# A tile's rank product moved four units behind its logits, the sinks set once, three casts folded away

## The edit

The rank product of tile q goes from step 10+4q to 14+4q, with `count` and `pick` on VectorE and the scatters on GpSimd behind it; `mark` goes to step 9+4q, right behind the search for the four best (`find`). `hot` and `chosen` get two buffers. Each of the four `prob` buffers gets one more column, which holds the sinks of one kv head, copied once ahead of the loop; the mask writes one column further right, and the exponent reads there and writes one place left of where it reads. `idx8` is kept per tile and compared directly as unsigned integers; the sums write `chosen` in bf16 and `slot` in int32 with no casts after them.

```diff
-    def chooses(st):
-        q, k = divmod(st - 9, 4)
-        return (q if k == 0 ...), (q if k == 1 ...)
+    def marks(st):
+        q, k = divmod(st - 9, 4)
+        return q if k == 0 ...
+    def counts(st):
+        q, k = divmod(st - 14, 4)
+        return q if k == 0 ...
...
                         if counted is not None:
-                            pe.wait_ge(s["chosen_bf_ready"], counted + 1)
-                            pe.matmul(m.ps[:, PT_A, 0:E], m.before_bf[:], m.chosen_bf[:], ...)
+                            pe.wait_ge(s["chosen_ready"], counted + 1)
+                            pe.matmul(m.ps[:, PT_A, 0:E], m.before_bf[:], m.chosen[:, counted % 2, :], ...)
...
-                        nc.vector.tensor_copy(m.prob[:, u % 4, :, W:W + 1], m.nsink[...])      # in mask(u)
-                            nc.vector.tensor_tensor_reduce(out=m.prob[:, u % 4, j, w0:W], ...)
+                            nc.vector.tensor_tensor_reduce(out=m.prob[:, u % 4, j, 1 + w0:1 + W], ...)
...
+                    for g in range(KV):                                                        # ahead of the loop
+                        nc.vector.tensor_copy(m.prob[:, g, :, W + 1:W + 2], m.nsink[...])
...
-                        nc.vector.tensor_copy(m.idxf[:, q, :], m.idx8[:, 0:TOPK])
-                        nc.vector.tensor_tensor(m.hot[:], bc(m.idxf[:, q, :, None], ...), ..., ALU.is_equal)
+                        nc.vector.tensor_tensor(m.hot[:, q % 2, :, :], bc(m.idx8[:, q, 0:TOPK, None], ...), ..., ALU.is_equal)
-                        nc.vector.tensor_reduce(m.chosen[:], m.hot[:]..., AXX, ALU.add)
-                        nc.vector.tensor_copy(m.chosen_bf[:], m.chosen[:])
+                            nc.vector.tensor_reduce(m.chosen[:, q % 2, :], m.hot[:, q % 2, :, :]..., AXX, ALU.add)
...
-                        nc.vector.tensor_reduce(m.slotf[:], m.picked[:], AXX, ALU.add)
-                        nc.vector.tensor_copy(m.slot[:, q, :], m.slotf[:])
+                            nc.vector.tensor_reduce(m.slot[:, q, :], m.picked[:], AXX, ALU.add)
...
-                            nc.scalar.activation(m.prob[:, u % 4, j, w0:W + 1], m.prob[:, u % 4, j, w0:W + 1], ACT.Exp, ...)
+                            nc.scalar.activation(m.prob[:, u % 4, j, w0:W + 1], m.prob[:, u % 4, j, 1 + w0:W + 2], ACT.Exp, ...)
...
-                        sent, choice = divmod(st - 11, 4)                                      # GpSimd's scatters
+                        sent, choice = divmod(st - 15, 4)
```

More of the change, by code:

```diff
@@ L543, in attention @@
              "proj_done x2_ready x2_sq ms_ready r3_ready x2T_done x2Ts_ready gate_done gate_ready kept "
-             "top_ready idx_ready idxf_ready hot_ready chosen_ready chosen_bf_ready rank_done slots_ready carry_ready picked_ready slotf_ready slot_ready biased_0 biased_1")
+             "top_ready idx_ready hot_ready chosen_ready rank_done slots_ready carry_ready picked_ready slot_ready biased_0 biased_1")
     PT_A, PT_B, YP, PREP_BANK = 4, 5, 6, 7
@@ L565, in attention @@
     END = U + 12
-    def chooses(st):
+    def marks(st):
         q, k = divmod(st - 9, 4)
-        return (q if k == 0 and 0 <= q < ROWS * TB else None), (q if k == 1 and 0 <= q < ROWS * TB else None)
+        return q if k == 0 and 0 <= q < ROWS * TB else None
+    def counts(st):
+        q, k = divmod(st - 14, 4)
+        return q if k == 0 and 0 <= q < ROWS * TB else None
     if True:
@@ L604, in small_read @@
                             pe.wait_ge(s["gate_ready"], q + 1)
-                        if chooses(st)[1] is not None:
-                            pe.wait_ge(s["carry_ready"], chooses(st)[1] + 1)
+                        if counts(st) is not None:
+                            pe.wait_ge(s["carry_ready"], counts(st) + 1)
                     def transposes(u):
@@ L624, in small_products @@
                         q, k = small(st)
-                        counted = chooses(st)[1]
+                        counted = counts(st)
+                        if st >= U:
+                            small_read(st - 1)
                         if k in (0, 2, 3) or counted is not None:
                             pe.wait_ge(s["PTs_a"], min(st + 1, U))
-                            if st >= U:
-                                small_read(st - 1)
                         if counted is not None:
-                            pe.wait_ge(s["chosen_bf_ready"], counted + 1)
-                            pe.matmul(m.ps[:, PT_A, 0:E], m.before_bf[:], m.chosen_bf[:], start=True, stop=True)
-                            pe.matmul(m.ps[:, PT_A, E:2 * E], m.ones_bf[:], m.chosen_bf[:], start=True, stop=True).then_inc(s["rank_done"], 1)
+                            pe.wait_ge(s["chosen_ready"], counted + 1)
+                            pe.matmul(m.ps[:, PT_A, 0:E], m.before_bf[:], m.chosen[:, counted % 2, :], start=True, stop=True)
+                            pe.matmul(m.ps[:, PT_A, E:2 * E], m.ones_bf[:], m.chosen[:, counted % 2, :], start=True, stop=True).then_inc(s["rank_done"], 1)
                         if k == 0:
@@ L691, in mask @@
                             dve.wait_ge(s["PT_b"], u - 3)
-                        nc.vector.tensor_copy(m.prob[:, u % 4, :, W:W + 1], m.nsink[:, g * HG:(g + 1) * HG, None]).then_inc(s["sinks_set"], 1)
                         for j in range(HG):
-                            nc.vector.tensor_tensor_reduce(out=m.prob[:, u % 4, j, w0:W], in0=S[u % 2][:, j, w0:W],
+                            nc.vector.tensor_tensor_reduce(out=m.prob[:, u % 4, j, 1 + w0:1 + W], in0=S[u % 2][:, j, w0:W],
                                                            in1=m.window[:, w0:W], scale=-(float(DH) ** -0.5), scalar=m.nsink[:, g * HG + j:g * HG + j + 1],
@@ L702, in inverse, with find @@
                         nc.vector.reciprocal(m.rden[:, u % 2, :], m.rowsum[:, u % 3, :]).then_inc(s["rinv_ready"], 1)
+                    for g in range(KV):
+                        nc.vector.tensor_copy(m.prob[:, g, :, W + 1:W + 2], m.nsink[:, g * HG:(g + 1) * HG, None]).then_inc(s["sinks_set"], 1)
                     mask(0)
                     mask(1)
-                    def choose(q):
-                        logit = m.logit[:, q % 2, :]
+                    def find(q):
                         dve.wait_ge(s["gate_ready"], q + 1)
-                        nc.vector.max(m.top8[:, q, :], logit).then_inc(s["top_ready"], 1)
+                        nc.vector.max(m.top8[:, q, :], m.logit[:, q % 2, :]).then_inc(s["top_ready"], 1)
@@ L710, in choose, with mark @@
                         dve.wait_ge(s["top_ready"], q + 1)
-                        if q >= 1:
-                            dve.wait_ge(s["idxf_ready"], q)
-                        nc.vector.max_index(m.idx8[:], m.top8[:, q, :], logit).then_inc(s["idx_ready"], 1)
+                        nc.vector.max_index(m.idx8[:, q, :], m.top8[:, q, :], m.logit[:, q % 2, :]).then_inc(s["idx_ready"], 1)
+                    def mark(q):
                         dve.wait_ge(s["idx_ready"], q + 1)
-                        nc.vector.tensor_copy(m.idxf[:, q, :], m.idx8[:, 0:TOPK]).then_inc(s["idxf_ready"], 1)
@@ L716, in choose @@
[L716 to L719, removed]
+                        if q >= 2:
+                            dve.wait_ge(s["picked_ready"], q - 1)
+                        nc.vector.tensor_tensor(m.hot[:, q % 2, :, :], bc(m.idx8[:, q, 0:TOPK, None], [P, TOPK, E]), bc(m.iota_e[:, None, :], [P, TOPK, E]),
@@ L720, in choose @@
                                                 ALU.is_equal).then_inc(s["hot_ready"], 1)
-                    def mark(q):
                         dve.wait_ge(s["hot_ready"], q + 1)
[L724 to L728, removed]
+                        if q >= 2:
+                            dve.wait_ge(s["rank_done"], q - 1)
@@ L730, in count @@
+                        with nc.allow_low_precision(reason="a token chooses an expert once or not: the sums are 0 and 1"):
+                            nc.vector.tensor_reduce(m.chosen[:, q % 2, :], m.hot[:, q % 2, :, :].rearrange("p k e -> p e k"), AXX, ALU.add).then_inc(s["chosen_ready"], 1)
                     def count(q):
@@ L740, in pick @@
                         if q >= 1:
-                            dve.wait_ge(s["slotf_ready"], q)
-                        nc.vector.tensor_tensor(m.picked[:], m.hot[:], bc(m.slots[:, None, :], [P, TOPK, E]), ALU.mult).then_inc(s["picked_ready"], 1)
+                            dve.wait_ge(s["slot_ready"], q)
+                        nc.vector.tensor_tensor(m.picked[:], m.hot[:, q % 2, :, :], bc(m.slots[:, None, :], [P, TOPK, E]), ALU.mult).then_inc(s["picked_ready"], 1)
                         dve.wait_ge(s["picked_ready"], q + 1)
[L744 to L748, removed]
+                        with nc.allow_low_precision(reason="three of the four terms are 0, the fourth is a whole number"):
```

(22 more changed lines are left out.)

## The computation

```python
h = rmsnorm(layernorm(x)); q, k, v = rope/split(h @ qkv_w + qkv_b)   # 16 heads, 4 kv heads, 64 wide
logits = where(mask, -inf, q @ k.T / 8)                     # window of 128 keys
attn = exp(logits - logaddexp(logsumexp(logits), attn_sink))
x = x + (attn @ v @ proj_w + proj_b)
h2 = rmsnorm(x)
topv, topi = top_k(h2 @ gate_w + gate_b, 4)                 # experts of each token
y2 = sum over the chosen experts of softmax(topv) * ffn_e(h2)
```

## Where the time went without the edit

| what | before |
|---|---|
| median of the runs | 1344.74 us |
| the profiled execution: its time, its span | 1347.94 us, 1346.2 us |
| busy: PE, DVE, ACT, POOL | 78%, 63%, 45%, 36% |
| sink copy L692, 115 in 150 to 900 us | 370 ns each |
| casts L715, L728, L748 (31 each, same stretch) | 534, 207, 425 ns each |
| mask and maximum L694 | 451 ns each, 512 |
| exponent L803 | 477 ns each, 512 |

### One profiled run, no edit

One profiled execution on the slowest core, in us unless ns is written; L12 is line 12 of the kernel. 1 busy time (PEld: TensorE's weight loads), 2 busy tenths in 40 slices (PEclk: granted clock), 3 DMA queues, 4 the chain that ended last, 5 costly groups with the idle time before them and its releaser, 6 DMA issues. The chain is left out here.

```text
span 1346.2 us, 37341 instructions
## 1 busy us (share of the span) xinstructions
PE 1047.8 (78%) x13570; PEld 758.0 (56%) x13570; DVE 846.1 (63%) x2913; ACT 610.4 (45%) x1964; POOL 491.2 (36%) x479
## 2 busy tenths in 40 slices
PE   4769887979888879798898832999987867667752
PEld 3536655656566556466566621888864544545442
DVE  5567777677787776767777732777644444345543
ACT  3447665655666656556666611333333312123200
POOL 1246256265354562653542230000017777700000
PEclk9779999999999999989899975999988777678765
DMA  9721011011011110110110007444422222200000
GB/s 254 233 83 59 17 54 58 20 59 48 33 58 33 50 61 19 60 47 34 50 40 18 18 24 227 126 134 133 135 72 51 52 58 58 54 11 11 10 12 18
DMA packets 101556, 87.22 MB, mean 65 GB/s; under 512 B 14848, under 2 KB 83072, under 8 KB 101376
## 3 DMA queue, kind: packets, MB, share of 16 engines
q1 hardware_dynamic: 76704, 56.72, 13.6%
q0 software_dynamic: 8192, 16.79, 4.3%
q10 hardware_dynamic: 16480, 11.32, 3.1%
HBM read 34.45 MB, written 29.36 MB: 47 GB/s over the span
## 5 line engine op out<-in xcount | busy, mean ns | idle before, releaser
L803 ACT ACTIVATE prob<-prob,negmx 128x257 f32<-128x257 f32 (+1 forms) x512 | 242.7, 477 | 52.9 <-DVE negmx L694 51.7
L887 POOL DMA_INDIRECT slots_x<-h,slot x128 | 127.1, 993 | 211.9 <-DVE slot L748 189.5
L694 DVE CUSTOM_DVE_ANT_0 prob<-ps,window,nsink 128x256 f32<-128x256 f32 (+1 forms) x512 | 199.1, 451 | 0.0
L403 POOL TENSOR_TENSOR swapped<-swapped,rope_sin 128x512 f32<-128x512 f32 x80 | 103.2, 1291 | 159.3 <-DMA swapped<-raw 158.8
L593 PE MATMUL ps<-qk 64*128 64x256 f32 (+1 forms) x1024 | 145.4, 407 | 6.2 <-PEq L88 5.8
L1384 POOL DMA_INDIRECT weu<-slots_y,slot_y x64 | 66.4, 1038 | 218.8 <-POOLq L88 199.6
L658 PE MATMUL ps<-probT,v 128*64 128x256 f32 x896 | 136.7, 423 | 2.1 <-DVE yT L785 1.9
L619 PE MATMUL ps<-ident,prob 128*128 128x128 f32 x896 | 129.7, 286 | 1.0 <-DVE carry L737 0.5
L619 PEld LDWEIGHTS ps<-ident,prob 128*128 128x128 f32 x896 | 98.6, 144 | 39.9 <-issue 28.6
L785 DVE TENSOR_TENSOR yT<-ps,yT 128x256 f32<-128x256 f32 x128 | 54.1, 423 | 104.8 <-ACT yT L855 102.6
L593 PEld LDWEIGHTS ps<-qk 64*128 64x128 f32 x1024 | 91.6, 206 | 34.9 <-issue 18.7
(11 more groups left out here) (219 smaller groups left out, 2004.0 us busy)
## 6 DMA issues: line engine op xcount, KB each, us to landing
swapped<-raw SPq DMA_DIRECT2D x160, 128.0 KB, 2.1
xblk<-slots_x SPq DMA_DIRECT2D x160, 64.0 KB, 2.0
slots_y<-yblk SPq DMA_DIRECT2D x40, 256.0 KB, 2.2
weu<-in_W_up ACTq DMA_DIRECT2D x2, 2048.0 KB, 15.6
acc<-in_x SPq DMA_DIRECT2D x4, 512.0 KB, 10.5
slots_x<-zero SPq DMA_DIRECT2D x4, 512.0 KB, 6.4
xT_kept<-xT SPq DMA_DIRECT2D x4, 512.0 KB, 4.3
x_biased<-xb SPq DMA_DIRECT2D x4, 512.0 KB, 5.6
```

Source lines behind the costliest of these rows:

```text
L403: nc.gpsimd.tensor_tensor(m.swapped[:, r % RING, :], m.swapped[:, r % RING, :], m.rope_sin[:], ALU.mult).then_inc(s["sin_ready"], 1)
L694: nc.vector.tensor_tensor_reduce(out=m.prob[:, u % 4, j, w0:W], in0=S[u % 2][:, j, w0:W], in1=m.window[:, w0:W], scale=-(float(DH) ** -0.5 ...
L803: nc.scalar.activation(m.prob[:, u % 4, j, w0:W + 1], m.prob[:, u % 4, j, w0:W + 1], ACT.Exp, bias=m.negmx[:, u % 2, j:j + 1], scale=-1.0, ...
L887: pool.indirect_dma_start(a["slots_x"][:, :], slots, m.h2[:, sent, :], None).then_inc(m.rows_sent, 16)
```

## Forecast, written ahead of the run

TensorE was taken to bound the attention stage; 80 us of waiting plus 42 us of clock gave a 122 us ceiling, near 1223 us. Less 25 us for new short waits, the likeliest time was 1246 us, between 1215 and 1290.

## On the chip

Change in run time: -7.1%.

The kernel takes 1247.6 us (median of 4 runs, 1243.4 to 1251.3) against 1342.4 us before: a ratio of 0.929, interval 0.925 to 0.933, 95 us less. The profiled execution spans 1247.6 us, where it spanned 1346.2 us; these two executions differ by 98.6 us, some 4 us more than the medians.

What follows compares the result with a forecast made beforehand.

Steps and rivals of the forecast that it cites:

- The wait ends, and on the path: Attention stage: TensorE's wait for the summed one-hot rows should end, about 80 us, all on the path.
- Why it ends: Rank product in the attention stage: its one-hot rows are made four units earlier than needed, ending the 79.6 us wait.
- The second price, the lower clock: Attention stage, 85 to 690 us: after idling TensorE runs at 1.2 instead of 2.4 GHz, losing about 42 us.
- The sinks and casts: VectorE, per row: 16 sink copies at 0.37 us and about 4.7 us of casts leave, so busy time falls to near 53.
- The deduction of 25 us: Attention stage: some short waits should appear in the chain of transposes, masks and exponents; a fifth to a quarter taken off.
- The ceiling of 122 us: Largest gain in the attention stage: 80 us of waiting plus 42 us of clock, a time near 1223 us.
- the likeliest time, 1246 us: Whole kernel: the single most likely time, between 1215 and 1290 us; faster had chance 0.94.
- The way it might have ended slower: ScalarE's shifted exponent takes twice its 477 ns, over 80 us a row, bounding the stage: near 1365 us; slower 0.03.

## Afterwards

### Why the prediction was right, and where its reasons were off

**The main cause.** TensorE bounded the attention stage and stood still in it for one wait of each tile, 79.6 us in 29 waits, because VectorE summed the tile's one-hot rows behind the four masks of the same step in which TensorE wanted the sums. Taking the sums in the step before, ahead of those masks, and nothing else of the change but the second buffers that this needs, brings the time from 1345.4 to 1276.9 us; that is 69 us of about 95. The lighter VectorE (sinks once, no casts) adds the rest: alone it gives 1306.7 us, with the sums taken early 1249.3 us. Alone the two halves give 69 and 38 us, 107 in sum, and joined about 95; some 12 us are thus counted in both, as is to be expected where both shorten one wait.

**The wait ends, and on the path: right.** The prediction took 80 us of waiting for the sums out of the path. That wait is gone, and in the trace TensorE's idle time in the stage falls from 99.9 to 28.9 us, by 71 us.

**Why it ends: half wrong.** The prediction, like the change, gave the reason that the sums are made four units earlier than they are needed. The change with the rank product put back by those four units took 1249.3 us against 1247.6 us, and with the copies and casts in place 1276.9 us without the distance against 1278.8 us with it. The distance brings nothing that can be measured in the whole time; it swaps short waits for the sums (13.0 us) against short waits for the counts (12.6 us). Behind the stage it even costs: GpSimd, which scatters the tokens' rows four steps later, has ten scatters left there and not six, and the routing step's wait is 21.3 to 21.7 us in the three kernels with the distance and 16.1 to 16.9 us in the five without. What counts is VectorE's order.

**The second price, the lower clock: right in kind, too large in size.** After a wait of 3.28 us the same products ran at 1.2 instead of 2.4 GHz, 1.98 against 1.08 us. The prediction put this at 42 us. With 12 products whose result nothing reads put ahead of each long wait of the kernel before, nothing else changed, the clock of the stretches read 1.00 and the time fell by 30 us; in the change the busy time of the same 4708 TensorE records fell by 32.5 us. The mean clock of whole stretches overstated the loss by some 10 us. About 5 us of this are the start of the stage, where some 10 us at the lower clock stand in both kernels (stretches, before and then after):

```profile
86.56:96.80 10.24, 7.18 (x39) 4.96 (x39) 4.40 (x30) 6.35 (x23) 0.00 (x0) 0.50 0.19 54
```

```profile
85.00:95.10 10.10, 6.72 (x36) 4.73 (x38) 4.39 (x31) 5.88 (x21) 0.00 (x0) 0.50 0.18 54
```

Of the other 74 us at the lower clock, up to 690 us, TensorE was busy for 71. By an estimate from these numbers the rest of the difference is that the slowed products took 1.83 times as long and not twice (1.98 against 1.08 us; some 3 us in all), and that in the few us of standing still no work was slowed (2 us). The Trainium skill, page "TensorE: Matmul & The Clock Gate", section "What's actually happening", says that "the default state is throttled, and activity releases the throttle". The run with the filled waits agrees: activity alone, though of no use, gave 30 us.

**The sinks and casts: mis-sized as a side matter.** The prediction used them only to show that VectorE would still fit beside a faster TensorE. In the runs they are worth some 30 us on top of the move (1278.8 to 1247.6 us), 12 to 14 us of them the sinks' (1261.2 us with the sinks copied again). VectorE, busy for 62.6 of 75 us with copies and casts in place, did fit by its share, but its work stands in one order, and what it does late in one step holds up counts and rope products that TensorE waits for in the next: 29.1 us of waiting for the counts with copies and casts in place, 10.0 us without.

**The deduction of 25 us: right by a sum of other things.** The ceiling of 122 us (80 us of waiting and 42 us of clock) was to lose 25 us to new short waits. In the profiled executions, which differ by 98.6 us, it lost some 10 us to the clock's overstated price, 9 us to idle time (12.6 us of new waits for the counts, while the wait that ended came to 84 us up to the end of the stage) and 5 us to the longer wait behind the stage, which the prediction had left as it was. New short waits are thus half of the deduction. That the likeliest time, 1246 us, lies within 2 us of the measured 1247.6 us is luck; the prediction's own terms give 1248 us.

**The way it might have ended slower: not met.** The exponent that reads one place off from where it writes takes 477 ns, as before. The price put on it does not follow either: over 80 us of ScalarE for a row of units is still less than the 85 us that a row took before, so that nothing in that sum makes the kernel slower, to 1365 us.

### What to carry to other kernels

Where the bounding engine waits on a helper, look first at what stands ahead of the producer in the helper's own order; one step earlier in that order was worth all that four units of distance were. Where the granted clock falls behind such a wait, count it twice: once as idle time, and once as the slower products behind it, taken from the same product at both speeds and not from a mean clock. A longer distance between producer and user also leaves more work at the end of the pipeline; here that cost 5 us. Small copies on a helper that is not full still cost where the bounding engine's next buffer or operand stands behind them.

### What the runs showed of the hardware

Some of VectorE's smallest instructions take several times as long beside an elementwise instruction of GpSimd, and seem to end only when it ends: in the kernel with the sums early and the sinks still copied in every unit, a sink copy that began 0.50 us into a GpSimd instruction of 1.26 us took 0.79 us, against 0.14 us otherwise. SBUF is the on-chip memory that both work in. In the timeline from 175 to 575 us of the kernel before, single rows sorted by whether a GpSimd `TENSOR_TENSOR` was running as they began or started within 0.1 us of it give these means:

```
VectorE instruction                     alone (rows)   beside GpSimd (rows)
copy of 4 sinks, SBUF to SBUF           0.27 us (47)   0.71 us (23)
cast of 4 indices, SBUF to SBUF         0.17 us (4)    0.80 us (14)
cast of 4 slots, SBUF to SBUF           0.17 us (8)    0.82 us (9)
one-hot comparison, two SBUF inputs     0.29 us (11)   0.57 us (7)
mask and maximum, 256 wide, from PSUM   0.48 us (136)  0.47 us (76)
reciprocal, SBUF                        0.17 us (46)   0.17 us (24)
sum of four terms, SBUF                 0.29 us (8)    0.29 us (9)
```

Of the 47 sink copies counted as alone, 16 began during one of GpSimd's scatters (`DMA_INDIRECT`) and took 0.25 to 1.13 us; the others took under 0.2 us.

The Trainium skill, page "GPSIMD Engine Reference", section "Specifications", says that GpSimd's SBUF interfaces are shared with VectorE, with contention for VectorE instructions "in a 2-port perf mode or with two SBUF inputs". The rows agree for the comparison, which has two SBUF inputs and suffers, and for what reads PSUM, the sums and the reciprocal, which have one at most and don't suffer; that the copies and casts run in such a mode is shown by no run here.

This also accounts for the comparison's longer mean after the change (391 to 615 ns, 150 to 900 us). Alone it takes 0.29 us in both kernels, with the cast indices and with the integers, so that the integers are not the cause. In the same stretch, 175 to 575 us, 14 of its 21 rows after the change stand beside a GpSimd instruction and take 0.95 us, where 7 of 18 did before: with the cast gone it meets the GpSimd instruction that the cast met.
